# Loading the adjacency matrix of a four-layer graph kernel: each half row cast once, six staging buffers

## The diff under test

Only the first stage is touched. Each half row is cast once, straight into `adj8`: the left half on ScalarE, the right half on VectorE, each with its own partial degree. TensorE reads the tile from `adj8`, and the four row buffers are gone; their place goes to two more staging buffers, six in all. A buffer is loaded again once its one reader is done. The adjacency loads follow those of x without waiting for the issue of the weights, and the product x W of the first weights waits for those weights alone, on a semaphore of its own. The transposes and copies of that product are placed between the casts of the first tiles; the small score weights of the attention are made after tile 8. The opening matmuls on zeros are left out, the first matmul of each bank starts its sum instead. The loops of the stage are written out on all engines.

```diff
         NH = N // 2
-        stage = [big[:, NH * q:NH * (q + 1)] for q in range(4)]
-        row_buf = [big[:, 2 * N + N // 4 * r:2 * N + N // 4 * (r + 1)] for r in range(4)]
-        zeros = row_buf[0].bitcast(BF16)[:, 0:512]
+        STAGES = 6
+        stage = [big[:, NH * q:NH * (q + 1)] for q in range(STAGES)]
...
-            sp.wait_ge(w_issued, 1)
-            for q in range(4):
-                sp.dma_start(stage[q], adj_t[q // 2][:, q % 2 * NH:(q % 2 + 1) * NH]).then_inc(stage_loaded[q], 16)
-            with sp.Fori(1, HALF) as i:
-                for q in range(4):
-                    sp.wait_ge(stage_read_act, 4 * i + q - 3)
-                    sp.wait_ge(stage_read_dve, 4 * i + q - 3)
-                    sp.dma_start(stage[q], adj_t[bass.ds(2 * i + q // 2, 1), :, q % 2 * NH:(q % 2 + 1) * NH].rearrange("a p n -> (a p) n"))\
-                        .then_inc(stage_loaded[q], 16)
+            for h in range(2 * T):
+                j, c = h // 2, h % 2
+                if h >= STAGES:
+                    sp.wait_ge(stage_read_dve if c else stage_read_act, (h - STAGES) // 2 + 1)
+                sp.dma_start(stage[h % STAGES], adj_t[j][:, c * NH:(c + 1) * NH]).then_inc(stage_loaded[h % STAGES], 16)
...
-            pool.wait_ge(prod_copied, GROUPS)
-            with pool.Fori(0, HALF) as i:
-                chain.body(i, 2 * 7)
-                for u in range(2):
-                    t = bass.ds(2 * i + u, 1)
-                    pool.wait_ge(rows_free, 2 * i + u + 3)
-                    pool.wait_ge(dinv_ready, 2 * i + u + 1)
-                    pool.sem_inc(pool_passed, 1)
...
+            pool.wait_ge(w_loaded, 16 * 6)
+            for j in range(T):
+                u, t = j % 2, slice(j, j + 1)
+                d = dinv[:, t].unsqueeze(2).to_broadcast([P, 1, F])
+                if j % 8 == 0:
+                    pool.wait_ge(prod_copied, j // 8 + 1)
+                pool.wait_ge(rows_free, j + 3)
+                pool.wait_ge(dinv_ready, j + 1)
...
-                rows = slice(e * F, (e + 1) * F)
-                act.dma_start(w0_d[rows, e * F:(e + 1) * F], w0).then_inc(w_loaded, 16)
-                act.dma_start(w1_d[rows, e, 0:F], w1).then_inc(w_loaded, 16)
+                act.dma_start(w0_d[e * F:(e + 1) * F, e * F:(e + 1) * F], w0).then_inc(w0_loaded, 16)
+            for e in range(2):
+                act.dma_start(w1_d[e * F:(e + 1) * F, e, 0:F], w1).then_inc(w_loaded, 16)
             act.dma_start(b0_b[:, :], b0.rearrange("(a n) -> a n", a=1).to_broadcast([P, F])).then_inc(w_loaded, 16)
...
-            act.sem_inc(w_issued, 1)
...
-            for grp in range(GROUPS):
-                copy_transposed(x_tr, grp, grp + 1)
-            act.wait_ge(prod_done, GROUPS)
-            def rows8(j, u, n):
-                for c in range(2):
-                    act.wait_ge(stage_loaded[2 * u + c], 16 * n)
-                    nc.scalar.activation(adj8[:, bass.ds(j, 1), c * NH:(c + 1) * NH].rearrange("p a n -> p (a n)"), stage[2 * u + c],
-                                         ACT.Copy, scale=ONE_FP8).then_inc(stage_read_act, 1)
+            def cast_half(j):
+                act.wait_ge(stage_loaded[2 * j % STAGES], 16 * (2 * j // STAGES + 1))
+                nc.scalar.activation(adj8[:, j, 0:NH], stage[2 * j % STAGES], ACT.Copy, scale=ONE_FP8, accum_out=deg2[:, 0, j:j + 1])\
+                    .then_inc(stage_read_act, 1)
+            def root_of_degree(j):
                 act.wait_ge(deg_ready, j + 1)
-                nc.scalar.activation(root[:, bass.ds(j, 1)], deg[:, bass.ds(j, 1)], ACT.Sqrt, bias=1.0, scale=1.0 / ONE_FP8).then_inc(root_ready, 1)
-            with act.Fori(0, HALF) as i:
-                for u in range(2):
-                    rows8(2 * i + u, u, i + 1)
+                nc.scalar.activation(root[:, j:j + 1], deg[:, j:j + 1], ACT.Sqrt, bias=1.0, scale=1.0 / ONE_FP8).then_inc(root_ready, 1)
+            copy_transposed(x_tr, 0, 1)
+            copy_transposed(x_tr, 1, 2)
+            cast_half(0)
+            copy_transposed(x_tr, 2, 3)
+            copy_transposed(x_tr, 3, 4)
+            root_of_degree(0)
+            for j in range(1, T):
+                if j == T - 4:
+                    act.wait_ge(prod_done, GROUPS)
+                cast_half(j)
+                root_of_degree(j)
...
-            pe.wait_ge(zero_ready, 1)
-            for b in range(4):
-                nc.tensor.matmul(bank[b][:, :], zeros[:, 0:P], zeros, start=True, stop=False, skip_group_check=True)\
-                    .then_inc(prod_done, 1)
-            with pe.Fori(0, T // 4) as i:
-                for u in range(4):
-                    pe.wait_ge(z_ready, 4 * i + u + 1)
-                    pe.sem_inc(pe_passed, 1)
-                    for it in range(T):
-                        for q in range(3):
-                            last = nc.tensor.matmul(bank[it // 8][:, (it % 8) * F:(it % 8 + 1) * F],
-                                                    row_buf[u].bitcast(FP8)[:, it * P:(it + 1) * P], z_part[:, u % 2, q, :],
-                                                    start=False, stop=False, skip_group_check=True)
-                        if it % 8 == 7 and it < T - 1:
-                            last.then_inc(bank_summed, 1)
-                    last.then_inc(rows_free, 1)
+            for j in range(T):
+                pe.wait_ge(z_ready, j + 1)
+                for it in range(T):
+                    for q in range(3):
+                        last = nc.tensor.matmul(bank[it // 8][:, (it % 8) * F:(it % 8 + 1) * F],
+                                                adj8[:, j, it * P:(it + 1) * P].bitcast(FP8), z_part[:, j % 2, q, :],
+                                                start=(j == 0 and it % 8 == 0 and q == 0), stop=(j == T - 1), skip_group_check=True)
+                    if j == T - 1 and it % 8 == 7 and it < T - 1:
+                        last.then_inc(bank_summed, 1)
+                last.then_inc(rows_free, 1)
...
-            v.memset(zeros, 0.0).then_inc(zero_ready, 1)
-            dve.wait_ge(w_loaded, 16 * 8)
...
-            for grp in range(GROUPS):
-                dve.wait_ge(prod_done, grp + 1)
-                v.tensor_copy(xw[:, 8 * grp:8 * grp + 8, :].rearrange("p a f -> p (a f)"), bank[6 + grp % 2][:, :]).then_inc(prod_copied, 1)
-            dve.wait_ge(prod_copied, GROUPS)
-            dve.wait_ge(prod_done, GROUPS + 4)
...
-            def cast_rows(j, r, n, first=False):
-                dve.wait_ge(rows_free, j + 1)
-                for c in range(2):
-                    q = r % 2 * 2 + c
-                    dve.wait_ge(stage_loaded[q], 16 * n)
-                    v.tensor_scalar(row_buf[r][:, c * NH // 4:(c + 1) * NH // 4].bitcast(U8), stage[q], ONE_FP8, 0.0, ALU.mult, ALU.add,
-                                    accum_out=deg2[:, c, bass.ds(j, 1)]).then_inc(stage_read_dve, 1)
-                    if c == 0 and not first:
-                        inverse_root(j - 1)
-                dve.wait_ge(stage_read_dve, 2 * j + 2)
-                v.tensor_tensor(deg[:, bass.ds(j, 1)], deg2[:, 0, bass.ds(j, 1)], deg2[:, 1, bass.ds(j, 1)], ALU.add).then_inc(deg_ready, 1)
+            def cast_half(j):
+                h = 2 * j + 1
+                dve.wait_ge(stage_loaded[h % STAGES], 16 * (h // STAGES + 1))
+                v.tensor_scalar(adj8[:, j, NH:2 * NH], stage[h % STAGES], ONE_FP8, 0.0, ALU.mult, ALU.add,
+                                accum_out=deg2[:, 1, j:j + 1]).then_inc(stage_read_dve, 1)
+            def degree(j):
+                dve.wait_ge(stage_read_act, j + 1)
+                dve.wait_ge(stage_read_dve, j + 1)
+                v.tensor_tensor(deg[:, j:j + 1], deg2[:, 0, j:j + 1], deg2[:, 1, j:j + 1], ALU.add).then_inc(deg_ready, 1)
             def inverse_root(j):
                 dve.wait_ge(root_ready, j + 1)
-                v.reciprocal(dinv[:, bass.ds(j, 1)], root[:, bass.ds(j, 1)]).then_inc(dinv_ready, 1)
-            cast_rows(0, 0, 1, first=True)
-            with dve.Fori(0, T // 4 - 1) as i:
-                for r in range(1, 5):
-                    cast_rows(4 * i + r, r % 4, 2 * i + r // 2 + 1)
-            for r in range(1, 4):
-                cast_rows(T - 4 + r, r, HALF - 2 + r // 2 + 1)
-            inverse_root(T - 1)
+                v.reciprocal(dinv[:, j:j + 1], root[:, j:j + 1]).then_inc(dinv_ready, 1)
+            def score_weights():
...
+            for j in range(T):
+                if j == T - 4:
+                    dve.wait_ge(prod_done, GROUPS)
+                cast_half(j)
+                if j < GROUPS:
+                    dve.wait_ge(prod_done, j + 1)
+                    v.tensor_copy(xw[:, 8 * j:8 * j + 8, :].rearrange("p a f -> p (a f)"), bank[6 + j % 2][:, :]).then_inc(prod_copied, 1)
+                degree(j)
+                inverse_root(j)
+                if j == 8:
+                    score_weights()
```

(46 more changed lines are left out.)

## What the kernel has to compute

```python
# x (4096, 64), adj (4096, 4096) of zeros and ones, symmetric; x and adj float32
def L0(x, adj, W, b):                       # graph convolution: what the change touches
    deg = adj.sum(axis=0) + 1.0
    dinv = rsqrt(deg)
    z = dinv[:, None] * (x @ W)
    return relu(dinv[:, None] * (adj.T @ z + z) + b)
# L1: 8-head attention masked by adj;  L2: Chebyshev terms, three products adj @ t;  L3: x and adj @ x
x = layernorm(x + L0(x, adj, ...))
x = layernorm(x + L1(x, adj, ...))
x = layernorm(x + L2(x, adj, ...))
out = layernorm(x + L3(x, adj))
```

## The kernel as it stood

| what | before |
|---|---|
| time, median of 3 runs | 1149.88 us |
| profiled execution: its own time | 1149.66 us |
| profiled execution: its span | 1147.9 us |
| VectorE busy | 1018.1 us (89%) |
| ScalarE busy | 960.7 us (84%) |
| TensorE matmul busy | 836.7 us (73%) |
| GpSimd busy | 88.3 us (8%) |
| issue of the two loads of x, on the queue of the adjacency loads | 0.73 to 2.37 us |
| packets on the instruction queue q8 | 118, 1.93 MB |
| mean granted TensorE clock | 0.869 |

### One profiled run, no edit

The page is one execution under the profiler, slowest core; times in us unless marked ns, Lnnn a source line. Parts: engine busy times, 40 slices in busy tenths (PEclk is TensorE's granted clock), DMA queues, the critical chain, the costliest instruction groups (busy, mean ns, idle before and its releaser), DMA issues.

```text
span 1147.9 us, 38720 instructions
## 1 busy us (share of the span) xinstructions
PE 836.7 (73%) x16892; PEld 761.1 (66%) x16892; DVE 1018.1 (89%) x1120; ACT 960.7 (84%) x510; POOL 88.3 (8%) x270
## 2 busy tenths in 40 slices
PE   3767766466677666776666665777389999999996
PEld 3667655266677666776666655767368787887784
DVE  5999997689999999999999999999977676779897
ACT  3777775399999999999999997999468687887885
POOL 0444442000000000000000004010000000000000
PEclk8888897678788897888989977988779999999998
DMA  8999992310100202002020020010000000000001
GB/s 264 405 403 417 406 413 87 106 76 3 75 3 3 77 3 75 3 3 77 2 76 3 3 76 3 8 39 3 2 1 1 1 1 1 1 1 1 1 5 33
DMA packets 21859, 90.59 MB, mean 79 GB/s; under 512 B 11232, under 2 KB 11488, under 8 KB 12512
## 3 DMA queue, kind: packets, MB, share of 16 engines
q1 hardware_dynamic: 20832, 88.35, 19.9%
q10 hardware_dynamic: 896, 0.20, 0.1%
HBM read 86.31 MB, written 2.23 MB: 77 GB/s over the span
## 4 chain that ended last, share of the span: by engine, by line
DVE 38%; PE 24%; issue 15%; ACT 12%; DMA 9%; DVEq 1%; ACTq 0%; POOL 0%; SPq 0%; POOLq 0%
PE bank L774 16%; DVE big L989 11%; DVE big L980 10%; DMA big<-in_adj_dram 8%; ACT big L581 6%; ACT low L581 4%; DVE big L859 4%; DVE ring L1084 3%; PE bank L737 2%; PE bank L788 2%; DVE low L959 1%; DVE low L980 1%; PE bank L785 1%; DVE low L968 1%; PE bank L719 1%
## 5 line engine op out<-in xcount | busy, mean ns | idle before, releaser
L581 ACT ACTIVATE big<-big,low 128x4096 fp8e4<-128x4096 f32 x108 | 394.7, 3696 | 12.3 <-PE bank L737 8.5
L737 PE MATMUL bank<-low,big 128*128 128x54 bf16 x6656 | 241.4, 197 | 151.3 <-DVE big L980 150.2
L737 PEld LDWEIGHTS bank<-low,big 128*128 128x128 fp8e4 x6656 | 222.3, 103 | 159.2 <-issue 159.0
L980 DVE TENSOR_TENSOR big<-big,adj 128x1024 int32<-128x1024 int32 x208 | 253.9, 1244 | 6.9 <-ACT big L581 4.4
L774 PE MATMUL bank<-ring,rhs 128*128 128x512 f32 x1024 | 249.6, 399 | 7.9 <-DVE ring L1084 6.9
L604 ACT ACTIVATE ring<-adj 128x2048 fp32r<-128x2048 fp8e4 x112 | 209.6, 1910 | 41.4 <-PE bank L774 41.3
L989 DVE TENSOR_SCALAR big<-big,low 128x4096 uint8<-128x4096 f32 x100 | 234.4, 2344 | 0.7 <-DVE low L1006 0.5
L774 PEld LDWEIGHTS bank<-ring,rhs 128*128 128x128 f32 x1024 | 190.9, 190 | 53.8 <-DVE ring L1084 13.5
L1084 DVE CAST ring<-adj 128x2048 fp32r<-128x2048 fp8e4 x144 | 173.9, 1223 | 40.3 <-PE bank L774 39.5
L581 ACT ACTIVATE low<-big,low 128x4096 fp8e4<-128x4096 f32 x48 | 177.3, 3694 | 0.0
L745 PE MATMUL bank<-low,adj 128*128 128x54 bf16 x4096 | 173.1, 198 | 0.0
(11 more groups left out here) (134 smaller groups left out, 482.7 us busy)
## 6 DMA issues: line engine op xcount, KB each, us to landing
big<-in_adj_dram SPq DMA_DIRECT2D x64, 1024.0 KB, 7.0
big<-scratch_rows SPq DMA_DIRECT2D x7, 2048.0 KB, 8.0
big<-scratch_rows SPq DMA_DIRECT2D x4, 512.0 KB, 4.1
feat<-in_x_dram SPq DMA_DIRECT2D x2, 512.0 KB, 5.6
scratch_x<-big SPq DMA_DIRECT2D x4, 256.0 KB, 3.3
big<-scratch_x SPq DMA_DIRECT2D x1, 1024.0 KB, 5.2
out_dram<-feat SPq DMA_DIRECT2D x8, 128.0 KB, 2.0
scratch_rows<-big SPq DMA_DIRECT2D x8, 16.0 KB
```

Of the source, the lines that this page charges most:

```text
L581: nc.scalar.activation(mask[k % RING].bitcast(FP8), s_row[e], ACT.Sigmoid, bias=k_cur[:, k:k + 1], scale=STEP, saturate=False).then_inc(cm ...
L737: last = nc.tensor.matmul(bank[SUM_BANKS[e][it // PER_BANK]][:, c0:c0 + C3], m8[:, it * P:(it + 1) * P], g[:, jt, e, :, :].rearrange("p q ...
L980: v.tensor_tensor(m32, m32, a32, ALU.bitwise_and).then_inc(mask_ready, 1)
```

## Expected

The prediction took the transfers to bound the adjacency stage: 8.6 us from an earlier last byte and 1.8 us behind it sum to 10.4 us, so 1149.9 - 10.4 = 1139.5 us, 8 in 10 between 1134.5 and 1146 us.

## Timing with the edit

The kernel now needs 0.62% less time.

The changed kernel takes 1142.28 us (median of 6 runs, 1139.58 to 1142.89) against 1149.6 us before (6 runs). The ratio is 0.9938, with a 95% interval of 0.9921 to 0.9955: faster by 0.6%, some 7 us. The profiled execution took 1141.22 us with a span of 1139.4 us, 8.5 us less than the 1147.9 us before.

What follows compares the result with a forecast made beforehand.

Steps and rivals of the forecast that it cites:

- the gap: Early in the adjacency stage: the DMA engines idle 36% of 15 to 25 us, 3.6 us, before the change.
- the halved casting brings nothing by itself: In the adjacency stage: casts take 2.3 us of VectorE and 1.9 us of ScalarE per row tile, but neither sets the pace.
- The earlier issue of the loads: At the stage's start: adjacency loads follow x from about 2.4 us instead of 5.95 us; last byte 8.6 us earlier overall.
- The mean rate: Transfers of x and the matrix: 68.2 MB at 411 GB/s take 166 us; with about 3 us of start, done near 169 us.
- the code as the way to a slower kernel: Written-out loops: code loading holds TensorE 2.0 us more per row, stage ends 16 us later, 1155 us; slower by over 0.5%: 0.05.
- The tail: After the last byte: last row's cast, degree, split and matmuls take 9.1 us instead of 10.9 us; 1.8 us saved.
- Behind the stage: Layer norm and attention run the same instructions, so the stage's 10.4 us is passed on whole, with no further gain.

## Review

### Why the prediction was right in the whole and wrong in its terms

The forecast was 1139.5 us with a range of 1134.5 to 1146 us, and faster by over 0.5% with a chance of 0.78. The measured 1142.3 us lies in it. The gain was forecast as 10.4 us, all of it in the stage that loads the matrix, and is 7.3 us between the medians. In the profiled executions, 8.5 us apart, only 4.3 us lie in that stage; 4.2 us came behind it, where the forecast had nothing. That the whole came so near is in part luck.

**The main cause.** In the kernel before, the four staging buffers held all that had been issued: the adjacency packets ran out from about 18 us on, the last at 20.2 us. The first casts, held up by the product of x, and the second engine's reading of the same buffer let the next load be issued only at 21.21 us; the DMA engines stood idle for 3.6 us on average. The change closes this gap, and the last adjacency packet ends at 174.5 instead of 178.2 us. Six buffers or the early casts close it, each by itself: with six buffers and the old start the kernel took 1142.7 us, with four buffers and the early casts 1143.5 us, against 1150.0 us before on that chip. With four buffers and the old start there was a gap of 1.6 us, and it took 1146.2 us against 1148.0 us before on another chip. That the gap would go was in the forecast, at its right size.

**That the halved casting brings nothing by itself** was right as long as no gap is open. With every half row cast twice again, four buffers and the early casts, 1143.8 us were measured against 1143.5 us without the second casts. The 127 us of work saved lay beside the transfers. It counts in one place: with the buffers full, a buffer that one engine reads is free sooner. With four buffers and the old start, but single casts and without the opening matmuls on zeros, the next load went out at 19.13 instead of 21.21 us, the gap was 1.6 us and not 3.6 us, and the last cast began 2.4 us earlier than before the change.

**The earlier issue of the loads** was a wrong step. The forecast let the last byte land 8.6 us earlier, 3.6 us for the gap and the rest for the start and a steady rate. The loads are issued 3.2 us earlier, but the adjacency packets begin at 6.9 us against 7.0 us before, because x, in packets of 256 B at some 254 GB/s from 3 to 5 us, holds the DMA engines until then. With the old issue put back and six buffers nothing was lost. An issue counts from when the queue gets to it. The Trainium skill, "DMA: Bandwidth & Descriptors", section Specifications, gives 512 B as the smallest transfer for full rate; the trace agrees, with 254 GB/s for the packets of 256 B and 417 GB/s over a stretch of those of 8 KB.

**The mean rate** was the second wrong step, and the larger one. Bytes over 411 GB/s gave 169 us for the last byte, with nothing for the code of the written-out loops. The engines were through at 170.7 us on average, 6.9 us earlier than before, but the last cast waits for the last of the sixteen, at 174.5 us, only 3.7 us earlier. What makes the last engines late is the code: 23 packets of 16 KB came before the last adjacency packet, against 3 before the change. Put together by their times, they fall on eight of the sixteen DMA engines, up to three on each while the matrix is loaded; each holds its engine for 1.07 us and the packet behind it takes 0.5 us longer. The eight engines without them ended at 168.6 us on average, where the sum had put the last byte, and at 170.7 us at the latest; the eight with them at 172.9 us on average and 174.5 us at the latest. With a third of the matmuls in the loop, and so 8 code packets, the engines without code ended at the same 168.6 us on average and the last adjacency packet at 171.1 us, 3.4 us earlier. With four buffers all sixteen engines ended between 172.3 and 174.6 us: they keep in step, and the last cast began at the same 175.1 us. The forecast named the code as the way to a slower kernel, but by a delay of TensorE; it came by the DMA engines. What the change takes with TensorE's loop alone left rolled was not run; that it would end the transfers near 171 us is an estimate from these times. The Trainium skill, "Runtime: NRT & Kernel Launch", section Instruction fetch mechanics, tells that an engine's code is fetched in blocks of 16 KiB over a DMA queue of its own, and calls the cost mostly hidden. The trace agrees on the size; beside saturated DMA queues the cost is not hidden here, 3.4 us at the last packet.

A gain that the forecast didn't have stands against this. The adjacency packets took 0.317 us on average against 0.324 us before, 3.6 us for each engine over its 512: the kernel before had 207 packets of over 0.35 us between 25 and 160 us, the changed one 25. The gap and this make more than the 3.7 us by which the last packet came earlier, and the code took the rest.

**The tail** was forecast 1.8 us shorter, for want of VectorE's backlog and GpSimd's. From the last adjacency packet to the end of the last matmuls it took 10.3 us before and 10.7 us after. VectorE had no backlog to lose: its last cast began 0.5 us behind the last packet both times. GpSimd had, and its split of the last tile now begins 3.1 us after the start of the last cast instead of 4.2 us. But the last tile's 96 matmuls took 4.52 us, with a granted clock of 0.63 from 180.7 to 185.3 us, instead of 2.96 us at 1.00. With other variants of the changed kernel they took 2.97 us, so this belongs to the one profile. VectorE's layer norm started on the first bank all the same and began 4.27 us earlier.

**Behind the stage** nothing was to change. In the profiled executions another 2.9 us were gained between layer norm and first mask, 41.3 us before and 38.4 us after. The matmuls of the third group of scores show where, after and before:

```profile
207.13 1.03 PE L694 MATMUL bank<-big,low 128*16 128x512 f32 x2 [0.69 <-ACT big L489]
208.10 1.35 PE L707 MATMUL bank<-low,big 128*128 128x160 f32 x8
```
```profile
211.87 1.89 PE L706 MATMUL bank<-big,low 128*16 128x512 f32 x2 [0.69 <-ACT big L498]
213.69 2.50 PE L719 MATMUL bank<-low,big 128*128 128x160 f32 x8
```

It is TensorE's clock: granted at 0.50 from 211.8 to 216.2 us before, and at 1.00 from 205 to 209 us after. In the other kernels with no gap the same stretch took 38.5 us (six buffers) and 39.9 to 41.2 us (four), with the gap of 1.6 us 41.9 us. Whether the change brings this or chance does is open; the seven us of gain hold some of it. Of the 8.5 us in the profiled executions the 4.3 us of the stage are explained by the experiments, the 2.9 us are only located, and 1.3 us lie scattered in the layers behind.

### What to carry to other kernels

Where transfers bound a stage, taking work off the engines beside them gives next to nothing; look for the moment at which every buffer is full and no load can be issued, and close that gap, by more buffers or by an earlier first reader: here one of them was enough. Count the code of a written-out loop as transfers too: it shares the DMA engines with the data, and not evenly. Forecast the end by the last DMA engine and not by bytes over the mean rate, and start the clock of a load when the queue reaches it, not at its issue.

### What the runs showed of the hardware

Sixteen DMA engines with equal shares of the matrix did not end together: with six half rows of 1 MB in the queue they ended over 7.0 us (167.5 to 174.5 us), with four over 2.3 us (172.3 to 174.6 us), and the last one at the same time.

Code came in packets of 16 KB, about one in 6 us while TensorE ran through its written-out loop, in turn over eight of the sixteen DMA engines. One took 1.07 us, against 0.31 us for an adjacency packet of 8 KB, and the adjacency packet behind it took 0.8 us.

Matmuls with one weight column and one moving column were no cheap filler: with two of them beside each full matmul TensorE was busy 20.0 of 20 us for 211 matmuls, 95 ns each at a granted clock of 0.50, where the full ones alone took about 45 ns at that clock (44 in 2.00 us) and 31 ns at 1.00 (96 in 2.97 us). The first small one started 164 ns behind the full one, the second 26 ns later, and the next full one 96 ns after that, so most of the time passes where the form changes.
